# Four value blocks back to back in every second group of an attention kernel

**Profile.** The page is one execution under the profiler, slowest core; times in us unless marked ns, Lnnn a source line. Parts: engine busy times, 40 slices in busy tenths (PEclk is TensorE's granted clock), DMA queues, the critical chain, the costliest instruction groups (busy, mean ns, idle before and its releaser), DMA issues.

```text
span 502.7 us, 7314 instructions
## 1 busy us (share of the span) xinstructions
PE 476.9 (95%) x2018; PEld 261.7 (52%) x2018; DVE 341.3 (68%) x913; ACT 233.5 (46%) x446; POOL 197.7 (39%) x281
## 2 busy tenths in 40 slices
PE   7889699999899999999999999999999999998984
PEld 6767255455454555445545545455444555444451
DVE  3585656977766777767777775767677767671495
ACT  1103255565734475445634482545634473357320
POOL 4453101622236615363426623462306613361155
PEclk9865779999999999999999997999999998999877
DMA  6072212432231233122322223122312222100000
GB/s 141 25 179 52 52 30 68 118 92 70 64 89 48 51 78 96 35 54 70 76 77 64 65 74 89 26 56 69 76 42 64 65 74 64 33 2 13 0 12 10
DMA packets 24852, 30.96 MB, mean 62 GB/s; under 512 B 9196, under 2 KB 11500, under 8 KB 24812
## 3 DMA queue, kind: packets, MB, share of 16 engines
q1 hardware_dynamic: 22556, 27.05, 21.4%
q0 software_dynamic: 1536, 2.46, 2.3%
q10 hardware_dynamic: 720, 0.98, 0.8%
HBM read 3.99 MB, written 1.05 MB: 10 GB/s over the span
## 4 chain that ended last, share of the span: by engine, by line
PE 83%; issue 5%; ACT 5%; DVE 4%; POOL 2%; DMA 0%; ACTq 0%; SPq 0%; POOLq 0%; DVEq 0%
PE ctx_ps L818 24%; PE s_ps L798 14%; PE st_ps L807 13%; PE sh_ps L895 9%; PE sh_ps L872 6%; PE sh_ps L887 3%; PE sh_ps L849 3%; PE sh_ps L853 3%; PE sh_ps L825 2%; ACT L511 2%; PE sh_ps L854 2%; PE sh_ps L839 2%; PE s_ps L895 2%; DVE neg_max L536 1%; PE st_ps L895 1%
## 5 line engine op out<-in xcount | busy, mean ns | idle before, releaser
L406 ACT ACTIVATE prob<-st_ps 128x512 f32<-128x512 f32 x256 | 138.9, 595 | 150.5 <-PE st_ps L807 148.9
L536 DVE TENSOR_REDUCE neg_max<-s_ps 128x1 f32<-128x512 f32 x256 | 164.6, 682 | 34.2 <-PE s_ps L798 33.4
L818 PE MATMUL ctx_ps<-prob,xa 128*64 128x512 f32 x512 | 142.5, 637 | 0.0
L798 PE MATMUL s_ps<-kst,qst 96*128 96x512 f32 x256 | 113.8, 488 | 4.7 <-DVE neg_max L536 4.4
L807 PE MATMUL st_ps<-qst,kst 98*128 98x512 f32 x256 | 88.3, 423 | 4.3 <-ACT prob L406 3.8
L798 PEld LDWEIGHTS s_ps<-kst,qst 96*128 96x128 f32 x256 | 47.7, 201 | 74.7 <-issue 40.4
L331 POOL TENSOR_TENSOR zsum<-z 128x256 f32<-128x256 f32 x31 | 23.1, 744 | 128.1 <-DVE z L622 128.1
L807 PEld LDWEIGHTS st_ps<-qst,kst 98*128 98x128 f32 x256 | 50.5, 199 | 27.2 <-ACT prob L406 12.6
L818 PEld LDWEIGHTS ctx_ps<-prob,xa 128*64 128x64 f32 x512 | 26.0, 137 | 40.8 <-issue 33.6
L895 PE MATMUL sh_ps<-wd,hid 128*128 128x512 f32 x96 | 46.7, 609 | 0.0
L317 POOL TENSOR_TENSOR rstd<-var,half 128x4 f32<-128x4 f32 x16 | 16.5, 1031 | 71.7 <-DVE var L575 71.7
(11 more groups left out here) (100 smaller groups left out, 534.8 us busy)
## 6 DMA issues: line engine op xcount, KB each, us to landing
qst<-raw_q SPq DMA_DIRECT2D x192, 64.0 KB, 2.0
kst<-raw_k SPq DMA_DIRECT2D x177, 64.0 KB, 2.0
qst<-shift_t SPq DMA_DIRECT2D x64, 4.0 KB
out<-res SPq DMA_DIRECT2D x8, 128.0 KB, 1.8
kst<-raw_k ACTq DMA_DIRECT2D x15, 64.0 KB, 2.2
rows<-emb,idx POOLq DMA_INDIRECT x32, 2.9
wd<-WdT SPq DMA_DIRECT2D x1, 512.0 KB, 5.4
w_raw<-weights SPq DMA_DIRECT2D x2, 192.0 KB, 3.7
```

Source lines behind the costliest of these rows:

```text
L406: AC.activation(prob[:, t % P_BUFS, :], st_ps[t % ST_BANKS][:, :], ACT.Exp, scale=-1.0).then_inc(p_done, 1)
L536: V.tensor_reduce(neg_max[:, n:n + 1], s_ps[(NT * b + n) % S_BANKS][:, :], AX.X, ALU.min).then_inc(max_done, 1)
L798: PE.matmul(s_ps[k % S_BANKS][:, :], qst[b % 2][0:3 * R, h, c * P:(c + 1) * P], kst[b % 2][0:3 * R, h, :], start=True, stop=True).then_inc ...
L818: last = PE.matmul(ctx_ps[d * C:(d + 1) * C, :], xa[b % 2][:, c, :], prob[:, (2 * m + d) % P_BUFS, :], start=(c == 0), stop=(c == J - 1))
```

**Old kernel.**

- time, median of 3: 503.14 us
- profiled execution: 504.86 us, span 502.7 us
- TensorE busy: 476.9 us (95%)
- VectorE busy: 341.3 us (68%)
- ScalarE busy: 233.5 us (46%)
- GpSimd busy: 197.7 us (39%)
- mean granted TensorE clock: 0.935

**Computes.**

```
h = token_mix(x)                         # two embeddings of 75, projected to 64, blended by a softmax
n = layernorm(h)                         # x is 8 x 512 tokens
q, k = n @ Q[h], n @ K[h]                # 8 heads, R = 32
attn = softmax(q @ k.T / 8)              # 512 x 512 per head
h = h + sum_over_heads((attn @ n) @ VO[h])
n = layernorm(h)
H = gelu(n @ W1 + b1)                    # hidden 256
probs = softmax(H @ Wg + bg)             # 8 experts, top one taken
h = h + probs[top] * (H @ Wd[top] + bd[top])
```

**Patch.** The probability buffers go from 8 to 16. The value blocks, until now one after the second score tile and one after the first small products of each group, are issued four together at the end of the transposed scores of every even group. The score tiles and transposed scores of a group are split into two halves, and the `BEFORE` small products go between them, on TensorE, and likewise on ScalarE and VectorE. The key projection of heads 4 to 7 (`k1`) goes from `BEHIND` of one group to `BEFORE` of two groups later; the rows `row3` and `row0` go from `BEFORE` to `BEHIND`.

```diff
-P_BUFS = 2 * QUAD
+P_BUFS = 4 * QUAD
...
-    ("x2_t", 12), ("row3", 4), ("vo10", 5), ("vo11", 5), ("row0", -2), ("vo20", 7), ("vo21", 7))
+    ("x2_t", 12), ("vo10", 5), ("vo11", 5), ("k1", -2), ("vo20", 7), ("vo21", 7))
...
-    ("q1", -4), ("k1", -4), ("hid0", 13), ("hid1", 13), ("gate", 14), ("y0", 15))
+    ("row3", 4), ("row0", -2), ("q1", -4), ("hid0", 13), ("hid1", 13), ("gate", 14), ("y0", 15))
...
 # ScalarE
-                    for t in range(QUAD):
+                    for t in range(2):
                         exp_probs(act, s // GR, s % GR * QUAD + t)
...
+                for b in due(s, "k1"):
+                    if b > 0:
+                        split_high(act, b, 1, "k")
+                if 0 <= s < GR * B:
+                    for t in range(2, QUAD):
+                        exp_probs(act, s // GR, s % GR * QUAD + t)
...
 # VectorE
-                for q in range(QUAD):
+                for q in range(2):
...
+                for b in due(s, "ev1"):
+                    y_out(dve, b, 1)
...
                             normalise_heads(dve, b, p, u)
+                for b in due(s, "k1"):
+                    split_low(dve, b, 1, "k")
+                for q in range(2, QUAD):
+                    b, n = divmod(QUAD * (s + LEAD) - 1 + q, NT)
+                    if 0 <= b < B:
+                        row_max(dve, b, n)
...
 # TensorE
-                for q in range(QUAD):
+                for q in range(2):
...
-                    if q == 1 and 1 <= s <= GR * B:
-                        context(pe, (s - 1) // GR, (s - 1) % GR * 2)
-                if 0 <= s < GR * B:
-                    for t in range(2, QUAD):
-                        scores_t(pe, s // GR, s % GR * QUAD + t)
...
+                for b in due(s, "k1"):
+                    project_qk(pe, b, 1, "k")
...
                 for u in range(2):
                     for b in due(s, f"vo2{u}"):
                         project_out(pe, b, 2, u)
-                if 1 <= s <= GR * B:
-                    context(pe, (s - 1) // GR, (s - 1) % GR * 2 + 1)
+                for q in range(2, QUAD):
+                    b, n = divmod(QUAD * (s + LEAD) - 1 + q, NT)
+                    if 0 <= b < B:
+                        scores(pe, b, n)
+                if 0 <= s < GR * B:
+                    for t in range(2, QUAD):
+                        scores_t(pe, s // GR, s % GR * QUAD + t)
+                if s % 2 == 0 and 2 <= s <= GR * B:
+                    for m in range(J):
+                        context(pe, (s - 2) // GR, (s - 2) % GR * 2 + m)
```

More of the change, by code:

```diff
@@ L55 @@
 WHEN = {**dict(BEFORE + BEHIND), **OTHERS}
-MOVED = {("stackq4", 0): -1, ("stackq5", 0): -2, ("q1", 0): -4, ("k1", 0): -4}
+MOVED = {("stackq4", 0): -1, ("stackq5", 0): -2, ("q1", 0): -4, ("k1", 0): -5}
 MOVED.update({(name, 1): 5 for name in ("p0", "p1", "logits")})
@@ L471, in _ @@
                 if 0 <= s < GR * B:
-                    for t in range(QUAD):
+                    for t in range(2):
                         exp_probs(act, s // GR, s % GR * QUAD + t)
-                if s == GR * B - 1:
-                    act.preload_act_table_set(GELU)
                 for b in due(s, "x_t"):
@@ L483, in _ @@
                     x_out(act, b, 1)
-                for p in (3, 0):
-                    for b in due(s, f"row{p}"):
-                        row_out(act, b, p)
+                for b in due(s, "k1"):
[4 more added lines that the diff above has]
+                        exp_probs(act, s // GR, s % GR * QUAD + t)
+                if s == GR * B - 1:
+                    act.preload_act_table_set(GELU)
                 for p in range(PAIRS):
@@ L489, in _ @@
                         ctx_out(act, b, p)
-                for p in (1, 2):
+                for p in range(PAIRS):
                     for b in due(s, f"row{p}"):
@@ L494, in _ @@
                     alpha_weights(act, b)
[L495 to L502, removed]
+                for which in "qk":
+                    for b in due(s, f"{which}0"):
+                        split_high(act, b, 0, which)
+                        if b == 0 and which == "k":
+                            for h in range(HG + 1):
+                                stack_keys(act, b, h)
+                for b in due(s, "q1"):
+                    if b > 0:
+                        split_high(act, b, 1, "q")
                 for n in range(2):
@@ L720, in _ @@
                                 shift_parts(dve, b, p)
+                for b in due(s, "ev1"):
+                    y_out(dve, b, 1)
+                    if b == B - 1:
+                        tail_mix(dve, b, 1)
                 for p in range(PAIRS):
@@ L733, in _ @@
                         head_values(dve)
[L734 to L737, removed]
                 for b in due(s, "route"):
@@ L757, in _ @@
                     moments(dve, b, 0)
[L758 to L761, removed]
+                for which in "qk":
+                    for b in due(s, f"{which}0"):
+                        split_low(dve, b, 0, which)
+                for b in due(s, "q1"):
+                    split_low(dve, b, 1, "q")
                 for b in due(s, "gate"):
@@ L938, in _ @@
                     next_layer_in(pe, b, 1)
-                for b in due(s, "row3"):
-                    shift_row(pe, b, 3)
                 for u in range(2):
@@ L943, in _ @@
                         project_out(pe, b, 1, u)
-                for b in due(s, "row0"):
-                    shift_row(pe, b, 0)
+                for b in due(s, "k1"):
+                    project_qk(pe, b, 1, "k")
+                    if b == 0:
+                        keep_warm(8)
                 for u in range(2):
@@ L971, in _ @@
                             keep_warm(20)
[L972 to L976, removed]
+                for p in (3, 0):
+                    for b in due(s, f"row{p}"):
+                        shift_row(pe, b, p)
+                for b in due(s, "q1"):
+                    project_qk(pe, b, 1, "q")
                 for m in range(M):
```

**Predicted.** The prediction took TensorE to bound the kernel, so work removed is gained and waits are lost. It summed 503 - 19 + 34 = 518 us, lowered to 513 us, with a range of 495 to 525 us.

**Outcome.** The kernel now needs 6.6% more time.

The kernel after the change takes 534.24 us (median of 10 runs, 532.23 to 536.88) against 501.34 us before (median of 10 runs): ratio 1.066, 95% interval 1.062 to 1.070. The forecast was 513 us with a range of 495 to 525 us: the right side, but a rise of 10 us where 33 us were measured.

A forecast was written before the change was run, and what follows sets the result against it.

The forecast's parts named there:

- the waits at x_t and x2_t: At the two transposes, TensorE comes before its input: some 2 us in six batches, 12 us; at x2_t 5 us.
- the lowering of the sum from 518 to 513 us: Whole kernel: some waits may overlap or be eased by the engines' new order, so 513 us was put first.
- The gain: Value matmuls on TensorE: 32 joins give 15 us, fewer switches between kinds of matmul some 4 us; together about 19 us.
- The wait behind the hidden layer: Around ScalarE's table loads, TensorE comes 2.4 us earlier and waits, in seven batches: about 17 us.
- The sum: Whole kernel: 503 us before, less 19 us gained, plus 34 us of waits, gives 518 us.
- The case for the other side: Waits fall into time long even groups give back, half vanish, 494 us; chance of faster by over 1% 0.27.

**Why the prediction had the side right and the size wrong.**

The main cause: joining the value blocks in fours left the odd groups without any (they last 4.2 to 4.9 us on TensorE in one steady batch), while ScalarE and VectorE kept all their work in them. TensorE waited 42.5 us more (span less busy time: 532.9 - 464.6 = 68.3 us, against 502.7 - 476.9 = 25.8 us before). Before x_t (the transpose of the first layernorm's output; x2_t is that of the second) TensorE had 10.1 us of work from the start of the odd group before the change and 5.6 us after it, while VectorE's result took 8.0 and 7.3 us. With the blocks in twos at the end of every group, and everything else of the change kept, TensorE had 7.5 us of work there, and the kernel took 490.97 us, 2.1% less than before the change (interval 1.2% to 3.0%). With VectorE's row maxima taken over a quarter of the columns and ScalarE's table loads left out, TensorE's order unchanged, it took 479.77 us.

Three steps of the forecast failed, all towards too short a time: the waits at x_t and x2_t (17 us forecast, 26.7 us measured), the clock (put at nothing, about 6 us), and the lowering of the sum from 518 to 513 us.

- *The gain: about 19 us, 15 from joined blocks and 4 from fewer switches.* Right. Sixteen value matmuls took 3.58 us from start to next start, four blocks before 4.04 us; 32 joins of 0.46 us are 14.7 us. Over the whole span TensorE's busy time fell by 12.3 us although 6 us more were lost to the clock (below), so the rest of the work fell by about 18 us. The 4 us for switches came with no row, and no run measures them alone; the remainder of 18 - 14.7 us is of that size.
- *The wait behind the hidden layer: 2.4 us in seven batches, 17 us.* The mechanism was right, the size somewhat high: the two table loads around the activations hold ScalarE, and the next group's transposed scores need exponentials behind them. In a steady batch TensorE waited 0.63 us for the shared bank and 1.30 us for the exponentials, against 0.18 us; over the span the rows of these two waits grew by 13.4 us (13.4 + 3.8 against 3.8). The table load took 1.28 us, twice a batch; the Trainium skill, "ScalarE: Activation LUTs", section "What ACT_TABLE_LOAD costs", has about 1283 ns, and the trace agrees. That section of the Trainium skill adds about 1380 ns of drain for a switch; here the load started right behind the exponentials, which ended at 251.97 us, and the first activation 1.30 us after it (251.99 to 253.29 us), so the trace shows no such addition.
- *The waits at x_t and x2_t: some 2 us and 0.7 us per batch, 17 us together.* The mechanism was right, the size too small. In steady batches they were 1.69 us and 1.35 us. Over the span they came to 28.3 us against 1.6 us. Nine steady waits make up 13.8 us of it; six in the first and last batches, which were reckoned like the others or not at all, make up 14.5 us: x_t waited 4.93 us in an early batch (where before the change a score waited 3.93 us), x2_t 2.62 us in the last. What the words "waits at x_t" hid is that x_t is only the first to ask. With both transposes moved behind the second score half the kernel took 536.75 us, and the wait stood at the next score, whose bank waits for a row maximum in the same VectorE queue.
- *The sum: waits of 34 us.* Measured 42.5 us. Waits at x_t and x2_t were 9.7 us above their term, those behind the hidden layer 3.6 us below theirs; the rest is small waits elsewhere, such as a score that waited 2.77 us for its keys in an early batch.
- *The step that was missing: the clock.* The sum priced the waits at their length. In the trace TensorE's granted clock falls to 0.5 (1.2 GHz) for 3.4 us behind the wait at the hidden layer: that wait ended at 256.5 us, the clock was down from 257.4 us, and sixteen value matmuls took 5.28 instead of 3.65 us. Over the span TensorE worked for 71.7 us at half clock, against 59.5 us before. At half speed that is 36 us lost against 30 us, an estimate of 6 us more. (The mean granted clock alone, 0.921 against 0.935, gives 9 us, but it counts time in which TensorE had nothing to do.) The stretches become rare when the waits do: in both kernels that have nearly none (blocks in twos; less work on VectorE and ScalarE) no steady batch had one. The Trainium skill, "TensorE: Matmul & The Clock Gate", section "HAM oscillation", describes a loop whose waits, about 3 to 5 us each, bring the clock down again in every pass; the trace agrees that the fall comes back from batch to batch, but it came here behind waits of 0.63 and 1.30 us.
- *Shading the sum from 518 to 513 us because waits might overlap.* Wrong: nothing was eased. Waits of 42.5 us and a clock loss of about 6 us, less a gain of about 18 us, are the 30 us between the two spans. The gain here is what is left over; its check is the 0.46 us per join.
- *The case for the other side.* Its 494 us does not follow from its own terms: with half of 34 us of waits gone and 19 us gained, 503 us become 501 us; and 494 us lies outside the stated range. What it hoped for did not come either: in the long even group VectorE idled 4.22 us until the gate product, and its work began behind it. (A small misreading beside it: TensorE's busy time in the middle was 59.60 and 59.64 us of 60, not 59.3 to 59.6; no term rests on it.)

What stays open: how far the halved groups and the moved k1 help or hurt by themselves. No run had the old order with joined blocks. Nor does any run show what exactly brings the clock down.

**What to carry to other kernels.**

On a saturated in-order engine, a long block of its work is also the cover under which the other engines finish theirs. Before gathering such blocks, add up for each stretch what every engine must do in it: the slowest sets the length of the stretch that lost its block, even when its share over the whole span is only 68%. Cover helps only work that can already start: VectorE idled 4.22 us in the long group, because its next work needed a product that came behind the blocks. Here joining in twos kept the cover and took 490.97 us, about 10 us less than before; when a wait shows up, see whether moving the product that waits helps or only hands the wait to the next one in the same queue.

**What the runs showed of the hardware that was not expected.**

The granted TensorE clock fell in steady batches whose waits were short: a wait of 1.3 us in a group, with TensorE busy before and behind it, was followed by 3.4 us at half clock, in most batches. The four waits of 1.68 and 1.69 us at x_t in the same trace were not; with the hidden layer moved one group earlier it was this wait at x_t that a fall followed. With one wait of 0.94 us per batch (blocks in twos) it did not fall in any steady batch. Yet before the change, with a wait of 0.19 us, it fell behind the hidden layer in some batches and not in others, so the length of one wait alone does not tell when the clock falls.
